# One scaled row of each block issued between two statistics steps on VectorE, and the gate's square computed on GpSimd

### Which function is being tuned?

```python
h = jnp.maximum(_layernorm(x, axis=-1), 0.0)
skip = h @ Wskip + bskip
gate = jax.nn.sigmoid(jnp.concatenate([skip, rst, skip - rst], axis=-1) @ Wg + bg)
rst = gate * skip + (1.0 - gate) * rst
mu = rst.mean(axis=-1, keepdims=True)
var = rst.var(axis=-1, keepdims=True)
rst = (rst - mu) * jax.lax.rsqrt(var + 1e-05) * ln_scale + ln_bias
out = x + jnp.where(rst > 0, rst, prelu_alpha * rst)
```

### What does the change do?

Row 3 of a block is scaled one step later, after the statistics and ahead of their aggregation. ScalarE's Exp gets `log(sqrt(eps))` as its bias, so it yields `sqrt(eps) * exp(-logit)`; GpSimd adds `sqrt(eps)` and squares the sum.

```diff
         egate = sb("egate", [P, 2, R])
-        root_eps = sb("root_eps", [P, 1])
+        root_eps = sb("root_eps", [P, R])
+        log_root = sb("log_root", [P, 1])
 ...
+            nc.gpsimd.memset(log_root[:, :], 0.5 * math.log(EPS)).then_inc(ident_ready, 1)
 ...
+            def gate_squares(k, b):
+                pool.wait_ge(egate_ready, k + 1)
+                nc.gpsimd.tensor_tensor(gate2[:, b, :], egate[:, b, :], root_eps[:, :], ALU.add).then_inc(gate_ready, 1)
+                pool.wait_ge(gate_ready, 2 * k + 1)
+                nc.gpsimd.tensor_tensor(gate2[:, b, :], gate2[:, b, :], gate2[:, b, :], ALU.mult).then_inc(gate_ready, 1)
+                pool.wait_ge(gate_ready, 2 * k + 2)
 ...  (GpSimd, step)
-                        pool.wait_ge(egate_ready, 2 * k)
 ...
                     pool.dma_start(dense_u(s), block_rows(x, k - 4), accum_op=ALU.add).then_inc(x_added[s], 16)
+                if live(k, 0):
+                    gate_squares(k, j % 2)
 ...  (VectorE: x_stats is split behind the statistics)
                 last.then_inc(xstats_ready, 1)
+
+            def x_moments(k, j):
+
+                b = j % 2
                 dve.wait_ge(xstats_ready, k + 1)
 ...
+            def scale_row(k, j, r):
+                return nc.vector.scalar_tensor_tensor(out=dense_u(j % UD)[:, r * F:(r + 1) * F], in0=wy[:, j % 2, r, 0:F],
+                                                      scalar=yscale[:, j % 2, r:r + 1], in1=lnb_bc[:, :], op0=ALU.mult, op1=ALU.add)
 ...  (VectorE, step)
                 if live(k, 3):
                     x_stats(k + 3, j + 3)
+                if live(k, -2):
+                    scale_row(k - 2, j - 2, R - 1).then_inc(u_ready, 1)
+                if live(k, 3):
+                    x_moments(k + 3, j + 3)
 ...
-                    for r in range(R):
-                        last = nc.vector.scalar_tensor_tensor(... row r of block k - 1 ...)
-                    last.then_inc(u_ready, 1)
+                    for r in range(R - 1):
+                        scale_row(k - 1, j - 1, r)
 ...  (ScalarE, step)
                     act.wait_ge(yscaled, 2 * k)
-                    nc.scalar.activation(egate[:, b, :], wy[:, b, :, F], ACT.Exp, scale=-1.0).then_inc(egate_ready, 1)
-                    act.wait_ge(egate_ready, 2 * k - 1)
-                    nc.scalar.activation(gate2[:, b, :], egate[:, b, :], ACT.Square, scale=EPS ** 0.5,
-                                         bias=root_eps[:, 0:1]).then_inc(egate_ready, 1)
+                    if not isinstance(k, int) or k >= 3:
+                        act.wait_ge(gate_ready, 2 * (k - 2))
+                    nc.scalar.activation(egate[:, b, :], wy[:, b, :, F], ACT.Exp, scale=-1.0, bias=log_root[:, 0:1]).then_inc(egate_ready, 1)
```

More of the change, by code:

```diff
@@ L3 @@
 from contextlib import ExitStack
+import math
 def gnn_layer(nc, x, src, dst, w_q, b_q, w_k, b_k, w_v, b_v, w_skip, b_skip, w_gate, b_gate,
@@ L207, in gnn_layer @@
         loaded = sem("weights_loaded")
-        NIDENT = 12
+        NIDENT = 13
         ident_ready = sem("ident_ready")
@@ L225, in gnn_layer @@
         egate_ready = sem("egate_ready")
+        gate_ready = sem("gate_ready")
         yscaled = sem("yscaled")
@@ L648, in step @@
                         dve.wait_ge(u_stored[s], 16 * turns(k, j, UD, -1))
-                    for r in range(R):
-                        last = nc.vector.scalar_tensor_tensor(out=dense_u(s)[:, r * F:(r + 1) * F], in0=wy[:, (j - 1) % 2, r, 0:F],
-                                                              scalar=yscale[:, (j - 1) % 2, r:r + 1], in1=lnb_bc[:, :],
-                                                              op0=ALU.mult, op1=ALU.add)
-                    last.then_inc(u_ready, 1)
+                    for r in range(R - 1):
+                        scale_row(k - 1, j - 1, r)
                 if isinstance(k, int):
@@ L677, in _ @@
             x_stats(0, 0)
+            x_moments(0, 0)
             x_stats(1, 1)
+            x_moments(1, 1)
             dve.wait_ge(loaded, 16 * NLOAD)
@@ L700, in _ @@
             x_stats(2, 2)
+            x_moments(2, 2)
             chain(nc.vector.tensor_scalar(negalpha_bc[:, :], alpha_bc[:, :], -1.0, None, ALU.mult))
```

### What did one profiled run look like?

How to read it: one execution, slowest core, us unless ns; L and a number is a source line. 1 busy time by engine, 2 the same in 40 slices (tenths; PEclk the granted TensorE clock), 3 DMA queues, 4 the chain that set the end, 5 groups by cost and what they waited for, 6 DMA issues and landing times. The chain is left out here.

```text
span 2208.2 us, 40941 instructions
## 1 busy us (share of the span) xinstructions
PE 2036.0 (92%) x9823; PEld 1436.4 (65%) x9823; DVE 2071.5 (94%) x6456; ACT 1795.8 (81%) x4772; POOL 1276.9 (58%) x1354
## 2 busy tenths in 40 slices
PE   2999999999999999999998999999999999999991
PEld 1666666666666666666675666666666666666661
DVE  6899999999999999999998599999999999999987
ACT  2999999999999999999997576766666766666762
POOL 1344444444444444444666667777777777777834
PEclk9999999999999999999999999999999999999995
DMA  4499999999999999999998423333333332333311
GB/s 144 120 271 272 264 265 275 265 270 263 275 270 270 267 265 275 265 269 271 283 291 222 152 85 110 107 107 98 113 108 107 110 106 97 110 108 110 108 61 48
DMA packets 124231, 412.66 MB, mean 187 GB/s; under 512 B 22056, under 2 KB 23638, under 8 KB 124130
## 3 DMA queue, kind: packets, MB, share of 16 engines
q0 software_dynamic: 56592, 177.02, 37.6%
q1 hardware_dynamic: 67538, 234.61, 28.2%
HBM read 259.34 MB, written 155.48 MB: 188 GB/s over the span
## 5 line engine op out<-in xcount | busy, mean ns | idle before, releaser
L1352 PE MATMUL y_ps<-wd_sb,hTe 128*128 128x257 f32 x3136 | 791.4, 395 | 0.0
L1352 PEld LDWEIGHTS y_ps<-wd_sb,hTe 128*128 128x128 f32 x3136 | 567.1, 191 | 150.1 <-issue 84.0
L1138 ACT ACTIVATE xn<-xt,xbias,rsqrt 128x256 f32<-128x256 f32 x784 | 404.6, 586 | 27.3 <-DVE xbias L563 26.0
L422 POOL TENSOR_TENSOR rsqrt<-moments,guard 128x8 f32<-128x8 f32 (+1 forms) x200 | 38.8, 194 | 615.9 <-DVE moments L554 600.3
L424 POOL TENSOR_TENSOR rsqrt<-rsqrt,nhalf 128x8 f32<-128x8 f32 (+1 forms) x200 | 327.6, 1638 | 15.6
L1177 ACT ACTIVATE prodT<-y_ps 128x256 f32<-128x256 f32 x784 | 286.2, 370 | 8.0 <-PE y_ps L1352 8.0
L549 DVE BATCH_NORM_STATS2 xstats<-xt 128x6 f32<-128x256 f32 x784 | 273.9, 411 | 7.0 <-DMA xt<-in_x 7.0
L517 POOL DMA_INDIRECT out_rows<-ut,idx_b x197 | 248.3, 1260 | 53.0 <-issue 52.9
L1242 ACT COPY vs<-y_ps 128x528 f32<-128x528 f32 x197 | 117.5, 596 | 191.2 <-PE y_ps L1424 118.1
L634 DVE TENSOR_TENSOR wy<-y_ps,lns_bc 128x514 f32<-128x514 f32 x392 | 247.1, 671 | 10.6 <-ACT prodT L1177 10.6
L487 POOL DMA_INDIRECT xt<-in_x,idx_b x197 | 213.1, 1082 | 59.5 <-issue 59.3
(11 more groups left out here) (185 smaller groups left out, 3909.7 us busy)
## 6 DMA issues: line engine op xcount, KB each, us to landing
xt<-in_x SPq DMA_DIRECT2D x196, 512.0 KB, 6.5
ut<-in_x POOLq DMA_DIRECT2D x100, 512.0 KB, 7.3
out_rows<-ut SPq DMA_DIRECT2D x100, 512.0 KB, 5.6
vs<-in_x POOLq DMA_DIRECT2D x96, 512.0 KB, 6.9
out_rows<-vs SPq DMA_DIRECT2D x96, 512.0 KB, 4.9
states<-acc SPq DMA_DIRECT2D x49, 536.0 KB, 3.4
xt<-in_x,idx_b POOLq DMA_INDIRECT x197, 2.9
out_rows<-ut,idx_b POOLq DMA_INDIRECT x197, 2.6
```

The lines of the kernel that those rows point to most:

```text
L1138: last = nc.scalar.activation(xn[:, b, r * F:(r + 1) * F], xt[:, j % XS, r * F:(r + 1) * F], ACT.Identity, bias=xbias[:, b, r:r + 1], scal ...
L1352: last = nc.tensor.matmul(y_ps[:, r, 0:F + 1], hT[:, b, (C * r + c) * P:(C * r + c + 1) * P], wd_sb[:, c, :], start=False, stop=(c == C - 1))
```

### How fast was the old version?

| what | value |
|---|---|
| time, median of 3 runs (lowest to highest) | 2212.41 us (2212.38 to 2212.65) |
| profiled execution: its own time / its span | 2210.24 us / 2208.2 us |
| busy over the span: PE, DVE, ACT, POOL | 92%, 94%, 81%, 58% |
| busy in 300 to 1100 us, in the node stage: PE, DVE, ACT, POOL | 746.08, 791.27, 791.89, 378.53 us of 800 |
| granted TensorE clock in 300 to 1100 us | 1.00 |
| DVE aggregation L554 in that stretch: idle time just before it | 5.8 us over 546 instructions |

### Faster or slower?

The kernel now needs 1.1% less time.

The changed kernel takes 2187.27 us (median of 4 runs, 2186.85 to 2190.24) against 2212.46 us: ratio 0.9889, 95% interval 0.9872 to 0.9906, so 25.2 us faster. 2192 us had been predicted.

A forecast was written before the change was run, and what follows sets the result against it. VectorE and ScalarE were taken to bound the node stage, with a ring through both allowing 0.10 us a block; 196 blocks x 0.10 = 20 us, from 2212.4 to 2192 us, range 2182 to 2207.

The forecast's parts named there:

- 0.12 us for this place: On VectorE between the four statistics and the first aggregation: an independent scaled row there saves 0.12 us a block.
- no slack: In the node stage VectorE and ScalarE are full at once, each busy for 791 of 800 us.
- the gate term's move: ScalarE loses the Square, about 0.2 us a block, and a wait for its Exp, so it does not stop VectorE.
- The ring: Node stage, xbias through xn, squares, second half of wy and combining op to the next xbias: 5.69 us a block.
- only 0.10 us a block: Node stage: the path through VectorE and ScalarE allows 0.10 of VectorE's 0.12 us gain a block.
- 0.10 us of hand-off: From the last square's read-out on ScalarE to the second half of wy on VectorE, put at 0.10 us.
- a 5.79 us block: Node stage: a block takes 5.79 us, and the gain of 0.10 us was counted for all 196 blocks.
- the two added operations: GpSimd, busy for only 379 of 800 us, has room for two short ops on four columns before its next moments.
- the rest of the kernel untouched: The edge stage was taken as unchanged, with no gain or loss there.
- The rival: ScalarE's squares to VectorE's wy: hand-off really 0.2 us, freed time becomes waiting, kernel stays at 2212 us; within 0.2%: 0.13.

### Why was the prediction nearly right, and which of its steps were not?

**The main cause.** The kernel became faster because VectorE, which sets the node stage's block, no longer stands between its statistics and their aggregation. The aggregation depends on the statistics and waited for their semaphore: it started 0.04 us after their end, while instructions without such a wait start 0.08 us before the end of the one ahead. With an independent row in between both seams overlap. With the gate on GpSimd in both kernels, the row alone takes the block from 5.76 to 5.635 us, 0.125 us of it, and the time from 2212.2 to 2187.3 us. The prediction's 0.12 us for this place was right.

The same seam shows where no statistics are. At the start of the edge stage of the changed kernel VectorE runs a few small instructions of the scaled rows' own kind, each of which waits for the one ahead and starts 0.03 us after that one's end:

```profile
1172.90 0.19 DVE L615 SCALAR_TENSOR_TENSOR ehalf<-eseed 128x8 f32<-128x8 f32 x1
1173.12 0.17 DVE L618 SCALAR_TENSOR_TENSOR ehalf<-emom,ehalf 128x8 f32<-128x8 f32 x1
1173.32 0.17 DVE L626 SCALAR_TENSOR_TENSOR erstd<-ehalf,eseed 128x8 f32<-128x8 f32 x1
```

**Both engines were full.** The prediction said that VectorE and ScalarE had no slack and that the gate term's move was what let VectorE's gain through. So it was. With the row moved alone the block fell only to 5.75 us, held up by ScalarE's Square just ahead of xn, and the kernel took 2196.8 us. With the gate moved alone the block was 5.76 us and the time 2212.2 us. Together they gave 5.635 us. The Square had been put at about 0.2 us of ScalarE: from the start of Exp to the start of xn it was 0.46 us before and is 0.23 after.

The two edits' worths do not add: 15.2 us and nothing alone, 25.2 together. The gate's "nothing" is a sum of two terms, since the loop gained 0.37 us a turn of eight blocks and the last four blocks of the stage gave 7.2 us back. In the loop the row alone took 0.73 us off a turn, the gate alone 0.37, both 1.38.

**The ring was sized too long.** The prediction put a ring through both engines (xbias, xn, squares, second half of wy, combining op) at 5.69 us and let only 0.10 us a block through. That step failed. With one statistics instruction less, which is not a part of the ring, the kernel ran this very ring in 5.54 us, so the ring needs no more than that: 0.20 us from xbias to xn instead of 0.25, which had held the wait behind the Square, 3.51 instead of 3.55 to the end of the squares, and 0.64 instead of 0.70 to the combining op, where the prediction had counted 0.10 us of hand-off. So the block fell by 0.155 us where 0.10 was said. In the changed kernel's own block the same steps do add up to 5.64 us, with 3.61 from xn to the end of the squares. 0.06 of that is ScalarE waiting for TensorE ahead of the squares, 11.7 us over the 196 blocks, so it is not a length that the ring needs. 0.12 us of it is the seam. The other 0.03 is in front of the scaled rows: in the loop before, they started 0.10 us behind the start of xbias, and 0.07 with the gate on GpSimd. What held them there stays open.

**The blocks at the loop's turn were not in the sum.** The prediction took every block for a 5.79 us block. Three of eight took 5.90 to 6.04 us and fell to 5.65 to 5.82 us. With them a turn of eight blocks fell by 1.38 us, 0.17 us a block; over 196 blocks that would have been 34 us. Why these three blocks are longer than the others stays open. In two of them VectorE's scaled rows started 0.24 us behind the start of xbias, in both kernels.

**GpSimd does not fit everywhere.** The prediction let the two added operations fit by the busy share of the loop, and called the rest of the kernel untouched. In the loop they fit: GpSimd still idles 1.97 us a block before its next add. In the last four blocks of the node stage it also issues the gathers for the edge stage, and there they do not fit: VectorE waited for it 7.1 us in four waits. With the gate's square left on ScalarE in the last nine blocks the kernel took 2181.4 us, 5.9 less. This is the term that was missing on the other side of the sum, and it is why a gain per block that was too small still gave a time within 5 us: the predicted 2192 us owes part of its closeness to two errors that cancel, and that much of it is luck.

**The rival.** The way to no gain, a hand-off of 0.2 us from ScalarE's squares to VectorE that makes the ring 5.79 us, did not come about: where VectorE waits for the squares, the second half of wy starts 0.03 to 0.04 us after the last read-out's end. No run shows the 0.10 of the prediction's sum.

**What sets the block now.** VectorE: without ScalarE's Exp the block stays (5.67 us, ScalarE 0.18 us idle), without one statistics instruction it falls to 5.54 us, where ScalarE is full. The ring does not set it either, since less work on VectorE outside the ring shortened the block. But it is close: in the changed kernel, too, the second half of wy starts 0.04 us after the last read-out's end, so squares any later would hold VectorE. Busy shares alone, 796 and 795 of 800 us after the change, could not have told them apart. One reason is in the overlap: with the row moved alone VectorE waited 0.08 us between the halves of wy, which only took away their overlap, and it still showed 795 of 800 us busy.

**The price of the semaphore.** The Trainium skill, VectorE: DVE Perf Modes, section "The DRAIN you can't avoid", reports chained copies that took the same time with a semaphore after each as with one at the end, and says that "the semaphore costs nothing extra here". In this kernel a wait for the result of the instruction just ahead costs 0.12 us at the seam in the trace and 0.125 us a block by the runs. The measurement decides for this case; whether the copies' semaphores were waited on in the same way, no run here shows.

### What carries over to other kernels?

On an engine that runs without gaps, look for instructions that wait for the one just ahead of them, and put an independent instruction of the same engine between the two. Here that added no work, and the seam was worth 0.12 us a block once ScalarE was relieved too; without that the block fell by 0.04. When two engines are both full, take work off both at once, and find the new limit by taking a little work off each alone, since busy shares didn't tell here. Work given to an engine with slack has to be checked in the stage where that engine is busiest, not in the average: this one gave back some 6 of 31 us in four blocks.

### What did the runs show of the hardware?

Small operations of GpSimd took longer beside certain operations of VectorE. The 128x8 add takes 0.20 us in the loop, but in three of the last blocks it took 1.32, 1.05 and 1.32 us. VectorE and GpSimd at the first of the three, in the changed kernel's timeline:

```profile
1137.68 1.28 DVE L665 SCALAR_TENSOR_TENSOR ut<-neg,onemalpha_bc,ut 128x1024 f32<-128x1024 f32 x1
1137.69 1.32 POOL L426 TENSOR_TENSOR rsqrt<-moments,guard 128x8 f32<-128x8 f32 x1
```

The other two adds began at 1145.58 and 1152.93, beside combining ops begun at 1145.30 and 1152.91. All three end 0.05 to 0.07 us after VectorE's combining op, at 1139.01, 1146.63 and 1154.25 against 1138.96, 1146.57 and 1154.18, whenever they had started. It looks as if they were held until that operation, which reads two tensors of SBUF, was through. Two more rows point the same way. In the first of the long blocks the add, at 1130.30, came 0.04 us ahead of the combining op and took 0.23 us, and the power behind it, begun during that op, took 2.55 us:

```profile
1130.61 2.55 POOL L428 TENSOR_TENSOR rsqrt<-rsqrt,nhalf 128x8 f32<-128x8 f32 x1
```

In a block of 5.64 us the power began at 1124.02, before the combining op at 1124.71, and took 1.66 us although the two overlap. The gather ahead of the add is not the cause: with the late gate squares on ScalarE the add follows such a gather too, ahead of the combining op, and takes 0.20 us. The Trainium skill, GPSIMD Engine Reference, section "Specifications", says that GpSimd's SBUF interfaces are shared with VectorE, with contention when a VectorE instruction has two SBUF inputs; the trace agrees, with 0.85 to 1.1 us of delay on a 0.20 us add. The gate's own add, 638 ns on average beside the scaled rows, fits this too. No run changed VectorE's operation alone, so the delay is measured and its mechanism is argued. It is a part of the loss in the last blocks: 0.85 to 1.1 us of the 1.8 us by which VectorE waits in a block.
